# Turning the negative maxima on VectorE and sending them in 32-wide pieces

### What is the reference?

```python
def proj(x, W, b):
    y = jnp.einsum('bsd,ed->bse', x, W) + b
    return y.reshape(B, S, H, Hd).transpose(0, 2, 1, 3)
...
attn = jnp.einsum('bhqd,bhkd->bhqk', q, k) * scale
attn_w = jax.nn.softmax(attn, axis=-1)
out = jnp.einsum('bhqk,bhkd->bhqd', attn_w, v)
...
x = x + jnp.tanh(g_xattn[0]) * _L0_xattn_ref(_layernorm(x, axis=-1), ctx_1024, ctx_1024, ...)
x = x + jnp.tanh(g_ffn[0]) * _L0_ffn_ref(_layernorm(x, axis=-1), ...)
```

### Which lines change?

VectorE transposes the whole 128x32 `msplit` in 32x32 blocks, straight from SBUF to SBUF. A 32x32 block transpose leaves each block in its own 32 partitions, so `mrow` is now 128x32: for each of the four 32-query blocks, 16 partitions of high parts and 16 of rests. Eight DMAs (two rows times four blocks) for each unit, of 16 pieces of 64 B each, put them in place; before, it was two DMAs of 16 pieces of 256 B each. The PE transpose into `misc_ps` and the ACT copy out of it are gone, as are PE's waits for that copy; where `misc_ps` still needs one, PE waits for DVE's `attn_ready` instead. DVE turns the maxima of unit u+1 ahead of the second group of maxima (`kt == 1`) of unit u's body. The diff, cut to its core:

```diff
@@ sizes
-        mrow = [sb(stB, f"mrow{i}", [2 * HPU * TPB, P], BF16) for i in range(2)]
+        mrow = [sb(stB, f"mrow{i}", [P, 2 * HPU * TPB], BF16) for i in range(2)]
+        QUADS = 4
+        NROWS = MROWS * QUADS * DMA
@@ sync
                     sp.wait_ge(mrow_ready, n + 1)
                     for i in range(MROWS):
-                        sp.dma_start(q6[g][ROWS + i:ROWS + i + 1, :, :].rearrange("o h (t p) -> o (h t) p", p=P),
-                                     mrow[g % 2][i * HPU * TPB:(i + 1) * HPU * TPB, :]).then_inc(mrow_in[g], DMA)
+                        rows = q6[g][ROWS + i:ROWS + i + 1, :, :].rearrange("o h (t k p) -> o k (h t) p", k=QUADS, p=P // QUADS)
+                        for k in range(QUADS):
+                            at = k * P // QUADS + i * HPU * TPB
+                            sp.dma_start(rows[:, k], mrow[g % 2][at:at + HPU * TPB, :]).then_inc(mrow_in[g], DMA)
@@ tensor
-                def max_transpose(b, g):
-
-                    u = UPB * b + g
-                    pe.wait_ge(msplit_ready, u + 2)
-                    if is_first(b) and g < 2:
-                        wait_if(pe, mrow_ready, u + 1)
-                    else:
-                        pe.wait_ge(attn_ready, u - 1)
-                    nc.tensor.transpose(misc_ps[0:2 * HPU * TPB, 0:P // 2].bitcast(BF16),
-                                        msplit[(g + 1) % 2][:].rearrange("p n c -> p (n c)"), identb[:]).then_inc(maxT_ready, 1)
...
-                    elif g == 0 or is_first(b):
-                        max_taken(b, g)
...
-                        max_taken(b, 2 + hf)
+                        pe.wait_ge(attn_ready, UPB * b + 1 + hf)
...
-                            if kt == 0 and not (is_last(b) and g == 3):
-                                max_transpose(b, g)
@@ scalar
-                def take_max(b, g):
-
-                    act.wait_ge(maxT_ready, UPB * b + g + 2)
-                    nc.scalar.activation(mrow[(g + 1) % 2][:], misc_ps[0:2 * HPU * TPB, 0:P // 2].bitcast(BF16), ACT.Copy).then_inc(mrow_ready, 1)
...
-                            if kt == 1 and not (is_last(b) and g == 3):
-                                take_max(b, g)
@@ vector
+                def turn_max(b, g):
+
+                    dve.wait_ge(msplit_ready, UPB * b + g + 1)
+                    if not (is_first(b) and g < 2):
+                        dve.wait_ge(mrow_in[(g - 2) % UPB], NROWS * (b if g < 2 else b + 1))
+                    nc.vector.transpose(mrow[g % 2][:], msplit[g % 2][:].rearrange("p n c -> p (n c)")).then_inc(mrow_ready, 1)
...
                         for kt in range(TPB):
+                            if kt == 1 and not (is_last(b) and g == 3):
+                                turn_max(*((b, g + 1) if g < 3 else (b + 1, 0)))
                             if ahead:
                                 maxima(mb, mg, kt, (0, 1))
@@ gpsimd, split_max
                     if not (is_first(b) and g < 2):
-                        pool.wait_ge(maxT_ready, u - 1)
+                        pool.wait_ge(mrow_ready, u - 1)
```

More of the change, by code:

```diff
@@ L571, in build @@
         msplit_ready = sem("msplit_ready")
-        maxT_ready = sem("maxT_ready")
         mrow_ready = sem("mrow_ready")
@@ L650, in _ @@
             def _(pe):
-                def max_taken(b, g):
-                    pe.wait_ge(mrow_ready, UPB * b + g + 2)
                 def scores(b, g, kt, h):
@@ L719, in out_transpose @@
                     u = UPB * b + g
-                    if is_tail(b):
+                    if is_tail(b) or g == 0:
                         pe.wait_ge(attn_ready, u - 1)
-                    elif g == 0 or is_first(b):
-                        max_taken(b, g)
+                    elif is_first(b):
+                        if g == 1:
+                            pe.wait_ge(bo_ready, 1)
+                        else:
+                            pe.wait_ge(attn_ready, u - 1)
                     elif g == 1:
@@ L740, in attn_transpose @@
                         pe.wait_ge(attnT_ready, 2 * (b - 1) + 1)
-                    elif not is_tail(b):
-                        max_taken(b, 1)
                     pe.wait_ge(attn_ready, UPB * b)
@@ L756, in project @@
                         pe.wait_ge(ds_read, 1)
-                    elif is_last(b) and hf:
-                        pe.wait_ge(attn_ready, UPB * b + 2)
                     else:
-                        max_taken(b, 2 + hf)
+                        pe.wait_ge(attn_ready, UPB * b + 1 + hf)
                     pe.wait_ge(woT_ready, 1)
@@ L775, in body @@
                             pe.wait_ge(unit_in[mg], NLOAD * (mb + 1))
-                        pe.wait_ge(mrow_in[g], MROWS * DMA * (b + 1))
+                        pe.wait_ge(mrow_in[g], NROWS * (b + 1))
                         for kt in range(TPB):
@@ L813, in _ @@
                                 last.then_inc(wobv_ready, 1)
-                            if g and h == 0 and qt == 3:
-                                pe.wait_ge(bo_ready, 1)
-                                max_transpose(0, -1)
                 over_batches(pe, body, B, True)
@@ L866, in _ @@
                 act_tile(act, NT + 1, B, 1, 2)
-                take_max(0, -1)
                 over_batches(act, body, B, True)
@@ L967, in _ @@
                     maxima(0, 1, h, range(TPB))
+                    if h == 0:
+                        turn_max(0, 0)
                 dve.wait_ge(bo_ready, 1)
```

### What did one profiled run look like?

How to read it: one execution, slowest core, us unless ns; L and a number is a source line. 1 busy time by engine, 2 the same in 40 slices (tenths; PEclk the granted TensorE clock), 3 DMA queues, 4 the chain that set the end, 5 groups by cost and what they waited for, 6 DMA issues and landing times. The chain is left out here.

```text
span 680.0 us, 20181 instructions
## 1 busy us (share of the span) xinstructions
PE 612.9 (90%) x6953; PEld 323.6 (48%) x6958; DVE 570.3 (84%) x1052; ACT 432.4 (64%) x822; POOL 249.7 (37%) x357
## 2 busy tenths in 40 slices
PE   1999998978999999999999999999999997588675
PEld 1777776742444444444444444444444443233254
DVE  7788888779899889989989989989989935499878
ACT  1344544420777767767767767767777784388694
POOL 6476777544025022222222222222223121399500
PEclk9999999886899999999999999999999999699988
DMA  8366655565133323334233334233122000000015
GB/s 248 107 185 177 179 167 161 151 156 105 38 62 84 62 61 76 54 61 73 55 63 74 50 64 76 47 66 74 47 68 67 9 2 1 0 1 0 1 63 185
DMA packets 74923, 54.73 MB, mean 80 GB/s; under 512 B 10755, under 2 KB 74371, under 8 KB 74886
## 3 DMA queue, kind: packets, MB, share of 16 engines
q1 hardware_dynamic: 74886, 54.24, 33.1%
HBM read 37.17 MB, written 16.78 MB: 79 GB/s over the span
## 5 line engine op out<-in xcount | busy, mean ns | idle before, releaser
L881 DVE TENSOR_REDUCE negm<-mx_ps 128x1 f32<-128x512 f32 x512 | 322.2, 683 | 39.3 <-PE mx_ps L669 34.9
L834 ACT ACTIVATE prob<-st_ps 128x512 f32<-128x512 f32 x512 | 279.5, 601 | 109.4 <-PE st_ps L660 106.6
L669 PE MATMUL mx_ps<-k,q 96*32 96x512 bf16 x2048 | 210.9, 395 | 5.8 <-DVE negm L881 4.4
L660 PE MATMUL st_ps<-q,k 98*32 98x512 bf16 x2048 | 205.3, 384 | 0.2
L682 PE MATMUL pv_ps<-prob,v_u 128*32 128x512 f32 x1024 | 133.6, 593 | 0.3 <-ACT oT L847 0.2
L669 PEld LDWEIGHTS mx_ps<-k,q 96*32 96x32 bf16 x2048 | 57.9, 97 | 104.1 <-DVE negm L881 65.5
L660 PEld LDWEIGHTS st_ps<-q,k 98*32 98x32 bf16 x2048 | 59.2, 96 | 75.3 <-ACT prob L834 30.7
L1005 POOL TENSOR_TENSOR msplit<-negm,onesf 128x16 bf16<-128x16 f32 x32 | 7.1, 221 | 235.8 <-DVE negm L881 231.3
L356 POOL TENSOR_TENSOR qk<-rc,rs 128x512 f32<-128x512 f32 x32 | 40.7, 1270 | 36.2 <-DVE rs L339 36.2
L311 ACT ACTIVATE part<-qkT_ps 128x512 bf16<-128x512 f32 x32 | 19.1, 597 | 44.1 <-PE qkT_ps L289 44.1
L360 POOL TENSOR_TENSOR part<-r,part 128x512 bf16<-128x512 f32 x32 | 38.2, 1192 | 11.0 <-ACT part L305 10.9
(11 more groups left out here) (138 smaller groups left out, 835.1 us busy)
## 6 DMA issues: line engine op xcount, KB each, us to landing
qk_parts<-part SPq DMA_DIRECT2D x48, 256.0 KB, 2.8
k<-qk_parts SPq DMA_DIRECT2D x192, 64.0 KB, 2.8
q<-qk_parts SPq DMA_DIRECT2D x192, 64.0 KB, 3.1
X<-in_x SPq DMA_DIRECT2D x8, 512.0 KB, 4.5
ctx<-in_ctxT SPq DMA_DIRECT2D x16, 256.0 KB, 4.3
out<-X SPq DMA_DIRECT2D x7, 512.0 KB, 3.0
q<-mrow SPq DMA_DIRECT2D x64, 4.0 KB, 2.7
wf<-in_w_down SPq DMA_DIRECT2D x1, 704.0 KB, 5.6
```

The costliest lines, as they stand in the source:

```text
L660: last = nc.tensor.matmul(st_ps[bank(i)][lo:lo + COLS, :], k6[g][:, h, kt * P + lo:kt * P + lo + COLS], q6[g][:, h, :], start=True, stop=True)
L669: last = nc.tensor.matmul(mx_ps[bank(i)][lo:lo + COLS, :], q6[g][0:ROWS, h, qt * P + lo:qt * P + lo + COLS], k6[g][0:ROWS, h, :], start=Tr ...
L834: nc.scalar.activation(prob[kt % 2][:, h, :], st_ps[bank(HPU * kt + h)][:], ACT.Exp, scale=SCALE).then_inc(exp_done, 1)
L881: nc.vector.tensor_reduce(negm[g % 2][:, h * TPB + qt:h * TPB + qt + 1], mx_ps[bank(TPB * h + qt)][:], op=ALU.max, axis=AX.X, negate=True) ...
```

### How fast was the old version?

| | |
|---|---|
| median of 3 runs (range) | 680.44 us (680.28 to 681.75) |
| the profiled execution's own time / its span | 681.77 us / 680.0 us |
| PE, DVE, ACT, POOL busy over the span | 90%, 84%, 64%, 37% |
| L694 PE transpose of the maxima | x32, starts from 160.4 to 546.0 us, 217 ns median |
| L839 ACT copy to `mrow`, between 250 and 450 us | x16, 262 ns each |
| PE busy, DVE busy, ACT busy between 200 and 300 us | 99.91, 89.06, 74.88 us |

### What was predicted before the run?

The prediction took PE to bound stage B, with DVE close behind: 7.1 us saved by the removed PE transpose, less 2.8 us (40%) for banks DVE holds, gives 4.3 us, or 676.1 us, range 672.5 to 681.5 us.

### What happened to the run time?

The edit cost 1.0% of the run time.

| | before | after |
|---|---|---|
| median (range) | 680.76 us (678.92 to 682.81, 6 runs) | 688.48 us (685.4 to 689.92, 6 runs) |
| ratio, 95% interval | | 1.0102, 1.0071 to 1.0133: slower by 1% |
| span of the profiled execution (its own time) | 680.0 us (681.77) | 683.6 us (685.4) |
| busy PE, DVE, ACT | 612.9, 570.3, 432.4 us | 613.1, 570.5, 428.4 us |
| first and 30th normalising of stage B | 194.56, 555.91 us | 195.51, 559.24 us |

The profiled execution is the shortest of the six after, so its trace shows 3.6 of the 7.7 us.

The account below looks back on a forecast made before the run.

Parts of the forecast that it names:

- PE bounds stage B, for it is busy 99.82 of 100 us: Stage B: PE busy 99.82 of 100 us, DVE 89.65, ACT 73.72, so work leaving PE's queue can shorten the span.
- The PE transpose costs 0.23 us a unit, at most 7.1 us: Stage B units: removing PE's transpose between score groups saves 0.23 us each, at most 7.1 us over 31.
- 40% of the gain is given back, as DVE holds the banks: Units with little other PE work: DVE now and then holds the score banks, taking 2.8 of the 7.1 us.
- The eight DMAs should not show; they are done inside the 9 us between the turn and the next unit: Each unit's DMAs of the maxima: even with several microseconds of issuing, done within 9 us; no cost expected.
- Otherwise some 685 us, for DVE delays each unit by 0.15 us more than PE saved: Rival: DVE's transpose behind the normalising costs 0.15 us net in 31 units, about 685 us; slower given 0.14.

### Why was the prediction wrong?

The forecast was 676.1 us, 4.3 us faster than the 680.44 us then known; measured were 688.48 us against 680.76, a ratio of 1.0102 (1.0071 to 1.0133). The main cause of the slowdown is the sync engine's issue time: a DMA of the maxima takes it some 0.6 us, be it of 1, 2 or 4 KB, and eight of them stand behind twelve loads on the same queue. Sending the maxima in eight DMAs and changing nothing else gave 687.82 us; the whole change with four DMAs of twice the size gave 680.08 us.

**PE bounds stage B, for it is busy 99.82 of 100 us.** Misleading. The busy time is a union of overlapping, modelled matmuls, and 0.1 us waits for banks vanish in it: in the same 100 us the weight loads waited 14.5 us, in 44 waits, for banks that DVE's maxima still read. With half a microsecond less of DVE work a unit (a lighter normalising), and no less on PE, the kernel before got faster by 0.7% (676.66 us). So DVE sets the pace together with PE.

**The PE transpose costs 0.23 us a unit, at most 7.1 us.** Wrong, and the reason why hardly any gain was there. The distance of 0.45 instead of 0.22 us between neighbouring score groups was read as the transpose's own time. It was a wait: the transpose wrote into the bank that DVE's normalising still read, until 356.58 us, and started at 356.73. With the lighter normalising, DVE was early, and the same transpose started together with the next score group and the groups stayed 0.22 us apart. The Trainium skill, "TensorE: Matmul & The Clock Gate", section "Part 3: Packing small matmuls — row/col tiling", says that matmuls on different tiles of the array run at the same time; the trace agrees, for groups of four 32-column matmuls, each group 0.38 us long, start every 0.22 us, and the transpose into 32 columns started with one. In the changed kernel the wait for the normalising was gone, and PE met others 0.5 and 1.1 us later in the unit: it halted twice for score banks, 0.23 us together. A kernel with neither transpose took 360.31 us over 29 units, against 361.35 before. With the lighter normalising on both sides, the change with four DMAs was ahead by 1.8 us over 29 units, 0.06 us each and not 0.23.

**40% of the gain is given back, as DVE holds the banks.** That PE would wait for DVE's banks was right, the size was wrong: with four DMAs, where PE stopped for no row of maxima, the 29 units kept 1.15 us (361.35 to 360.20) of 29 x 0.23 = 6.7. And DVE's new transpose was not the cause. It takes 0.20 us and moves the next reduction by 0.13; with and without it 29 units took the same (360.22 and 360.31 us), and in two of the four units of a batch it stands just ahead of the projection, where DVE idles 1.5 us for PE anyway.

**The eight DMAs should not show; they are done inside the 9 us between the turn and the next unit.** This is the step that made a small gain a loss: eight DMAs and no other change, 687.82 us; the whole change with four, 680.08 us. The issuing time was never worked out, and the 9 us were counted from the turn, not from when the queue comes free. The queue's own rows had the numbers already in the kernel before: twelve loads 2.74 + 3.52 us, two rows of maxima 1.14 us, so 0.57 us each. Eight make 4.6 us at least, after 6.3 us of loads, then about 2 us to land, 12.9 us in all, where the first three units last 11.3. After the change the eight took 5.66 us there, one of them alone 1.31 us, and PE stood still for 1.83 us at 229.75; one unit went from 11.27 to 13.16 us. The long units (12.9 and 13.2 us) hide it. The one short unit of a middle batch grew by only 0.1 us (11.28 to 11.39): there the loads took 5.5 us and the eight 4.9. So the middle of the stage kept its pace. The Trainium skill, "DMA: Bandwidth & Descriptors", section "Issuing engines are not separate DMA queues", says that the time to initiate a DMA is usually small relative to the DMA itself; here issuing took 0.6 of the 1.7 us from issue to landing of a 1 KB DMA, eight times in a row, and the measurement decides. The Trainium skill, "Perfetto Trace Analysis", section "What "DMA-bound" means", names the issuing sequencer, its track solid with DMA slices, as one of the things that can bind; the sync engine's queue after the change, without a break from 215.76 us to the stop at 229.75, is that case.

**Otherwise some 685 us, for DVE delays each unit by 0.15 us more than PE saved.** The time was nearer than the forecast's, but by luck, for the reason did not hold: no unit of the middle batches became longer than before by more than 0.13 us, and those that did were the short ones, which the kernel with eight DMAs alone lengthened as well (11.40 us) and the one with four did not (11.27).

Left open: the trace after shows 3.6 us of loss and the six runs 7.7. Its execution is the shortest of them (685.4; four others lie between 688.17 and 689.92). More and longer stops at the same waits would fit, for their length hangs on some tenths of a microsecond of an issue, but no trace of a long run was there to show it. In that trace the first stop, of 2.53 us, delays stage B by only 0.95 us (first normalising 194.56 to 195.51), as PE had come to it 1.65 us earlier than before. Open is also what part of the 1.8 us over 29 units with the light normalising is PE's transpose and what ACT's copy. And no run sent eight DMAs ahead of the loads or from another engine's queue, which would set the time to issue apart from whatever else comes with each DMA.

### What carries over to other kernels?

Count DMA issues for each queue as one counts work for an engine: their number times the time of one, behind what already stands in that queue, against the shortest period that they have to fit in. When a layout needs many small pieces, put them in few DMAs: the same 128 pieces a unit in four DMAs cost nothing, in eight 1.2%. And before a gap in an engine's timeline is booked as the cost of the instruction in it, look at what that instruction waits for; taking away a wait between two engines that are close together moved it here to the next buffer that they share.

### What did the runs show of the hardware?

- Issuing on the sync queue costs by the DMA, not by its bytes: 0.57 us each for the two of 4 KB, 0.62 each for eight of 1 KB in the middle of the stage and 0.71 in the first batches of the changed kernel (where single ones took 1.09 and 1.31), 0.66 for each of four of 2 KB. The loads of 64 KB took 0.46 each in most series of six, and up to 0.70 early in the stage (4.19 us for six, at 190.88 us).
- VectorE's transpose of 128x32 bfloat16 took 0.20 us, and the next reduction started 0.13 us after it.
- A bfloat16 PE transpose into 32 columns started together with the four 32-column matmuls behind it (both at 353.42 us, with the light normalising), and the groups stayed 0.22 us apart.
- 64-byte pieces landed no later: 1.7 us from issue for a DMA of 16 of them, against 2.7 us for 16 of 256 B (medians); where only two such DMAs of 64-byte pieces went out in a unit, it was 2.6 us.
